# DLRM forward pass on one core: one Gram step of 64 column-tiled matmuls per unit in place of two, and a third part of Z with 128 rows

### What does this kernel compute?

```python
x = numerical_input                              # (2048, 13)
for w, b in bot_params:                          # 512, 256, 128
    x = relu(x @ w.T + b)
emb = vmap(lambda tbl, idx: tbl[idx])(emb_tables, categorical_inputs.T)
concat = concatenate([x[:, None, :], transpose(emb, (1, 0, 2))], axis=1)   # (2048, 27, 128)
inter = einsum('bnd,bmd->bnm', concat, concat)
ti, tj = tril_indices(27, -1)
y = concatenate([x, inter[:, ti, tj], zeros((2048, 1))], axis=1)           # 480 wide
for w, b in top_params[:-1]:                     # 1024, 1024, 512, 256
    y = relu(y @ w.T + b)
return y @ w.T + b                               # (2048, 1)
```

### Which lines change?

The Gram products of a unit become one step of 64 matmuls that fills one 2 KB bank of gp, and one copy to X of 448 columns per partition. The step is put behind chunk 1 of the next unit. Consecutive units use gp's two halves in turn. The head's list of positions for front steps is two entries shorter. Z gets three more zero columns (384 in all), so that the third back step has 128 columns, and layer 0's fourth tile contracts over 128 rows, the last four with zeros in place of one.

```diff
-GROUPS = 8
+GROUPS = 16
 GRAMS = UNIT // (S * GROUPS)
...
-PAIR_SLOTS = sum((b - a) * (ITEMS - 1 - a) for a, b in PAIR_RECTS)
-PAIR_ROWS = [P, P, PAIR_SLOTS + 1 - 2 * P]
+PAIR_SLOTS = 3 * P - 1
+PAIR_END = sum((b - a) * (ITEMS - 1 - a) for a, b in PAIR_RECTS)
+PAIR_ROWS = [P] * 3
...
-        steps += [st for k in range(CHUNKS) for st in [("chunk", U, k)] + ([("gram", U - 1, k // 2)] if k % 2 else [])]
+        steps += [st for k in range(CHUNKS) for st in [("chunk", U, k)] + ([("gram", U - 1, 0)] if k == 1 else [])]
...
-HEAD_FRONT = [3, 5, 8, 10, 11, 13, 13, 15, 16, 16, 18, 20, 20, 22, 23, 23, 25, 27, 27]
+HEAD_FRONT = [3, 5, 8, 10, 11, 13, 13, 15, 16, 18, 20, 20, 22, 23, 25, 27, 27]
...
-        gp = ctx.enter_context(nc.psum_tensor("gp", [P, 2, 2 * GROUPS, ITEM_PITCH], F32))
+        gp = ctx.enter_context(nc.psum_tensor("gp", [P, 2, GROUPS, ITEM_PITCH], F32))
...
-                    gp[0:GRAM_M, h % 2, 0:GROUPS, 0:GRAM_N].rearrange("p q (l j) -> p q l j", l=2))
+                    gp[0:GRAM_M, (GRAMS * U + h) % 2, :, 0:GRAM_N].rearrange("p q (l j) -> p q l j", l=2))
...
-                    dve.memset(Z[:, :, PAIR_SLOTS:PAIR_SLOTS + 1], 0.0).then_inc(pads, 1)
+                    dve.memset(Z[:, :, PAIR_END:PAIR_SLOTS + 1], 0.0).then_inc(pads, 1)
...
-                            last = pe.matmul(gp[lane:lane + ITEM_PITCH, h % 2, i, 0:GRAM_N], E[:, p + s], E[:, p + s, 0:GRAM_N],
+                            last = pe.matmul(gp[lane:lane + ITEM_PITCH, (GRAMS * U + h) % 2, i, 0:GRAM_N], E[:, p + s], E[:, p + s, 0:GRAM_N],
```

### Where does the old version spend its time?

One profiled execution on the slowest core, in us unless ns is written; L12 is line 12 of the kernel. 1 busy time (PEld: TensorE's weight loads), 2 busy tenths in 40 slices (PEclk: granted clock), 3 DMA queues, 4 the chain that ended last, 5 costly groups with the idle time before them and its releaser, 6 DMA issues.

```text
span 625.4 us, 18643 instructions
## 1 busy us (share of the span) xinstructions
PE 581.2 (93%) x8168; PEld 541.2 (87%) x8168; DVE 234.6 (38%) x621; ACT 220.6 (35%) x468; POOL 410.3 (66%) x425
## 2 busy tenths in 40 slices
PE   1887759799999999999999999999999999999997
PEld 0556539789899999999899999999999999998997
DVE  4463432444442234333432334223422343234322
ACT  4796523334343224321432234222422143213211
POOL 6777777777777777777777777777777777400000
PEclk9998957979999999999999999999999999999999
DMA  4453692479847993599539971998179945983490
GB/s 124 136 149 85 188 349 52 140 265 387 330 149 250 323 324 121 186 318 326 190 114 329 317 263 54 312 334 318 55 242 334 295 152 164 323 276 135 147 373 21
DMA packets 30724, 139.94 MB, mean 224 GB/s; under 512 B 8851, under 2 KB 9107, under 8 KB 18355
## 3 DMA queue, kind: packets, MB, share of 16 engines
q1 hardware_dynamic: 17332, 111.46, 49.3%
q0 software_dynamic: 13312, 27.29, 15.3%
HBM read 126.12 MB, written 12.59 MB: 222 GB/s over the span
## 4 chain that ended last, share of the span: by engine, by line
PE 74%; POOL 15%; issue 5%; DMA 2%; DVE 2%; ACT 1%; ACTq 0%; POOLq 0%
PE mp L705 21%; PE mp L706 19%; PE mp L707 19%; POOL G L435 15%; PE gp L809 7%; PE tp L793 5%; DMA G<-tables,idx_all 2%; PE tp L821 2%; PE tp L832 1%; ACT staged L517 1%; DVE B L589 1%; DVE B L604 0%; POOL E L417 0%; DVE A L589 0%; DVE A L604 0%
## 5 line engine op out<-in xcount | busy, mean ns | idle before, releaser
L435 POOL DMA_INDIRECT G<-tables,idx_all x416 | 407.6, 980 | 129.3 <-issue 122.3
L517 ACT ACTIVATE staged<-mp,biases 128x256 f32<-128x256 f32 (+1 forms) x200 | 100.5, 502 | 298.0 <-PE mp L707 296.6
L565 ACT ACTIVATE E<-tp 128x512 f32<-128x512 f32 (+1 forms) x128 | 66.8, 522 | 63.5 <-PE tp L793 63.5
L604 DVE CAST B<-staged 128x256 fp32r<-128x256 f32 x80 | 24.7, 308 | 167.4 <-ACT staged L517 167.4
L793 PE MATMUL tp<-ident,G 128*128 128x128 f32 x416 | 69.9, 282 | 17.7 <-DMA G<-tables,idx_all 16.8
L705 PE MATMUL mp<-B,W 128*128 128x256 f32 (+2 forms) x272 | 82.3, 303 | 1.9 <-ACT staged L517 0.9
L706 PE MATMUL mp<-B,W 128*128 128x256 f32 (+2 forms) x272 | 77.1, 283 | 0.0
L707 PE MATMUL mp<-B,W 128*128 128x256 f32 (+2 forms) x272 | 77.0, 283 | 0.0
L705 PE MATMUL mp<-A 128*128 128x256 f32 x256 | 76.9, 301 | 0.0
L604 DVE CAST A<-staged 128x256 fp32r<-128x256 f32 x96 | 30.4, 316 | 122.3 <-ACT staged L517 121.2
L705 PE MATMUL mp<-A,Wring 128*128 128x256 f32 x256 | 75.9, 297 | 0.0
(11 more groups left out here) (84 smaller groups left out, 1107.6 us busy)
## 6 DMA issues: line engine op xcount, KB each, us to landing
Wring<-w_split SPq DMA_DIRECT2D x42, 1024.0 KB
A<-w_split SPq DMA_DIRECT2D x42, 1024.0 KB
G<-tables,idx_all POOLq DMA_INDIRECT x416
raw<-wstream SPq DMA_DIRECT2D x12, 512.0 KB, 6.4
w_split<-Wring SPq DMA_DIRECT2D x6, 1024.0 KB, 7.2
w_split<-A SPq DMA_DIRECT2D x6, 1024.0 KB, 8.0
raw<-wt SPq DMA_DIRECT2D x5, 512.0 KB, 3.8
raw<-xt SPq DMA_DIRECT2D x2, 384.0 KB, 4.5
```

The source lines that it names most:

```text
L435: pool.indirect_dma_start(loaded(U, j), None, tables, bass.IndirectOffsetOnAxis(idx_all[:, at:at + 1], 0)).then_inc(gathered[U % 2][k], 16)
L517: last = act.activation(staged[:, (ns - 1) % 2, 0:w], mp[:, mp_bank(st), 0:w], ACT.Relu, bias=biases[:, col:col + 1])
L565: act.activation(dst, src, ACT.Copy).then_inc(tp_act, 1)
L604: dve.tensor_copy(hi[:, 0:w], whole).then_inc(h_hi, 1)
```

### What were the times without the change?

| | |
|---|---|
| median of 3 runs | 626.16 us (624.55 to 626.57) |
| the profiled execution's own time | 627.2 us |
| its span | 625.4 us |
| PE busy | 581.2 us (93%), 8168 instructions |
| PEld busy | 541.2 us (87%) |
| DVE busy | 234.6 us (38%) |
| ACT busy | 220.6 us (35%) |
| POOL busy | 410.3 us (66%), 425 instructions |
| gram matmuls (L809), PE | 55.8 us, 4096 records, mean 198 ns |
| X copies (L649), DVE | 64, median 557 ns |
| chain of waits | PE 74%, POOL 15% |

### Did it help?

Slower: a run takes 1.6% more time than it did.

The change made the kernel slower: 637.65 us (632.99 to 638.26, 4 runs) against 625.37 us (624.55 to 626.57, 4 runs), a ratio of 1.0162 with a 95% interval of 1.0137 to 1.0187. The profiled execution took 637.3 us, its span is 635.5 us.

The account below looks back on a forecast made before the run. The prediction took TensorE to bound the kernel, with POOL's gathers as the limit. It summed 626.2 - 8.4 (switches) - 1.3 (Z's third part) + 0.2 (first segment's X copy) = 616.7 us, range 612.5 to 621.5 us.

Parts of the forecast that it names:

- TensorE is the bound, so what leaves its stream leaves the time: From 158 to 558 us TensorE is busy nearly throughout; time taken from its stream leaves the kernel if gathers keep up.
- 28 switches into the 32-column form and back saved at 0.3 us, 8.4 us: In the Gram steps of segments 1 to 7, one switch less per unit, 28 units at 0.3 us, saves 8.4 us.
- Starving for instructions as the strongest way to a slower end: 64 Gram products in a row starve TensorE: 32 stalls cost 16.6 us, giving 633 us; chance of a slower kernel 0.04.
- Third part of Z, 1.3 us: Turning back Z's third part takes 0.46 us with 128 columns instead of 0.65 us, seven times, saving 1.3 us.
- X copies off the path, but for 0.5 us in the first segment: X copies cost no time except in the first segment: a doubled copy adds about 0.5 us, the saved switch returns 0.3.
- POOL as a limit, and the wait in segment 1: POOL's gathers limit segments to 65.2 us, just reached; later use may recover part of the 4.79 us wait at 126 us.

### Why was the prediction wrong?

**What sets the measured time.** Sixty-four Gram products in a row (a burst) are 256 instructions of TensorE, a whole 16 KB block of its instruction stream, and they are gone in 1.6 us. Where such a burst of the changed kernel starts between 59 instructions ahead of a block boundary and 3 behind it, the block behind the next boundary has not landed in time and TensorE stands idle there, for 0.5 to 2.3 us from start to start. All these gaps end 1.25 to 1.50 us after the landing of a transfer of instructions. In segments 2 to 7, in which 24 units are worked off, there are ten of them, 13.5 us, where the kernel before has none. With 25 tiny products put ahead of everything, so that the bursts lie 100 instructions further on in the blocks, the same kernel took 621.1 us in place of 637.7 us.

**TensorE is the bound, so what leaves its stream leaves the time.** Right, and the loss came by the same way: TensorE's busy time stayed at 580 us and the idle time was added.

**28 switches into the 32-column form and back saved at 0.3 us, 8.4 us.** The size was right, the term was not earned. With the gathers issued for the first six units only, and the bursts moved so that none stalls, a step of 64 adds 1.41 us to the stream of ordinary products; without those gathers two steps of 32 add 1.75 us: 0.34 us a unit. The step that failed is that a row of 64 was priced as twice a row of 32 less a switch, as if instructions always came as fast as they are used. Two supplies run short in a longer row. One is the block of instructions, above. The other is a pause of 0.1 to 0.3 us that TensorE makes around each of POOL's gathers, visible only in short products: half of the old steps of 32 had one, nearly every step of 64 has two, so that it costs 1.95 us with gathers and not 1.41 us. Even with the stalls shifted away and all gathers kept, the Gram steps of 24 units added 46.0 us to the stream against 47.6 us before: of 8.2 us that the 24 saved switches are worth (24 x 0.34), 1.5 us are left.

**Starving for instructions as the strongest way to a slower end.** The mechanism was named, from a single idle time of 0.52 us inside one Gram group at 159.2 us in the kernel before, priced at 633 us, and given 0.04. That idle time stood at instruction 3264, 192 modulo 256, the same number as every later one. It was the evidence, and it was treated as an accident: two Gram steps of the kernel before began 2.5 us apart just there. Stronger evidence in the same trace was overlooked. At 84 us the kernel before has its two Gram steps in a row, 128 records as in the changed kernel, and a gap of 1.80 us without a releaser follows at 88.94 us, at 191 modulo 256. The prediction had the frequency wrong (ten of the 24 bursts of segments 2 to 7 are followed by a gap, not all) and the length too (up to 2.3 us and not 0.5 us, since a transfer has to start and land). That its price of 633 us lies near the 637.65 us measured is therefore in part luck: too many stalls of too short a length. Where these gaps end, TensorE also fell to 1.2 GHz twice in segments 2 to 7, for 3.4 us, which costs up to 1.7 us each. The balance of segments 2 to 7: ten gaps, 13.5 - 10 x 0.12 = 12.3 us; clock, up to 3.4 us; undisturbed Gram steps and back steps, -1.5 - 1.1 us; sum 13.1 us, measured 412.13 - 398.86 = 13.3 us.

**Third part of Z, 1.3 us.** Right: the transposes of 128 columns took 0.46 us and not 0.65 us, and with the padding alone the six segments took 1.2 us less; the whole kernel's time, 625.5 us with an interval of 0.5% around its ratio, can't show it.

**X copies off the path, but for 0.5 us in the first segment.** Right. With the long copies and the one release kept, but the products sent in two portions as before, the kernel took 624.35 us, as the kernel before. The other way round, with short copies kept and the two steps of 32 directly in a row, it took 630.7 us, slower by 0.9 to 1.7%. In the first segment TensorE waits 1.0 us for the last copy in place of 0.8 us: 0.2 us and not 0.5 us.

**POOL as a limit, and the wait in segment 1.** Right in direction: from 165 us on TensorE waits for no gather in the changed kernel, and its segment 1 took 72.7 us in place of 75.9 us, in spite of three new stalls. That POOL's pace of 65.2 us a segment would just not bind was hardly put to the test: segments 2 to 7 took 68.7 us each, and 66.1 us with the stalls shifted away, without a wait for a gather. The 3.2 us of segment 1 are why the span of the profiled execution grew by 10.1 us, where segments 2 to 7 lost 13.3 us.

The Trainium skill, "Runtime: NRT & Kernel Launch", section "Instruction fetch mechanics", says that the cost of crossing a 16 KiB boundary is "mostly hidden". The trace agrees in the main for the kernel before (gaps of 1.80 and 0.71 us at two of 65 boundaries), and not for the changed one (thirteen gaps behind 100 us). The same section gives TensorE a store of 2048 instructions, and further down only two blocks. Here TensorE ran dry within 256 instructions of a boundary, which fits the two blocks and not the 2048.

What stays open: what starts a transfer of instructions (ahead of the thirteen gaps it began 1.4 to 4.4 us behind the previous boundary, so that a burst could outrun it, at the others from 1.5 us ahead of it to 5.9 us behind it); whether the transfers of weights, in stretches where the DMA engines are about 70% busy, delay it (not tried); and by what a gather holds up TensorE. The gathers are shown to be the cause of the pauses; the path between the two engines is not shown.

### What carries over to other kernels?

Count the instructions of a burst, not only its time: where TensorE uses a few hundred in one or two microseconds, ordinary long products between shorter bursts are what lets the instruction stream catch up, and merging steps takes them away. An idle time that waits for "issue" alone, even a single one in the kernel before, should be numbered in its engine's stream; if it always ends at the same number modulo 256, move the burst or split it, and expect any edit ahead of it to move it too. A saving worked out from the undisturbed piece of a trace holds only if the longer piece stays undisturbed.

### What did the runs show of the hardware that was not expected?

- A block boundary of the instruction stream can cost TensorE 2.3 us when 256 short instructions lie between two of them (2.7 us at 127.55 us with two steps of 32 in a row); TensorE goes on 1.25 to 1.50 us after the block's transfer has landed; a hundred added instructions made the kernel 2.6% faster (621.1 against 637.7 us).
- POOL's gathers, one every 1.25 us, go with two short pauses of TensorE in rows of short products, about 0.1 us ahead of a gather's recorded start and 0.4 us behind it, 0.1 to 0.3 us long. Ordinary products hide them: their mean distance from start to start is 0.125 us with the gathers and without. Without gathers a step of 64 products fell from 1.95 to 1.41 us.
- An idle time of 1.8 us was followed by 3.4 us at 1.2 GHz (342.0 us), one of 2.04 us at 270 us was not.
